# Attention in a five-layer fp32 kernel: another order for the subtraction, the query copies and the preparation of the next sequence

## What was changed

GpSimd subtracts for unit t+2 in step t where it did unit t+3. The queries of a group are set one head per engine and step: heads 0 (ScalarE) and 2 (GpSimd) in odd step t for group (t+5)/2, heads 1 and 3 in the next even step; the strips are freed after heads 1 and 3. Keys are set in the odd step. The norm, "T", "q" and "k" of a sequence are done two steps earlier (in the last two steps of the sequence two before it), "v" in step 1 where it was 3, and SyncE's order of stores and loads is written anew. The computation is the same.

```diff
@@ -1116,7 +1116,7 @@
         pd = S.count("a_prep_dve", NSEQ, ("q", "k", "v"))
         q_out, k_out, v_out = S.dma("a_q_stored", NSEQ, ("first", "second", "third", "last")), S.dma("a_k_stored", NSEQ, ("first", "second", "third", "last")), S.dma("a_v_stored", NSEQ)
         strip_in = [S.dma(f"a_strips{p}_in", NG // 2, ("k", "q")) for p in range(2)]
-        q_set, q_set2, k_set = S.count("a_queries_set", NG), S.count("a_queries_set_pool", NG), S.count("a_keys_set", NG)
+        q_set, q_set2, k_set = S.count("a_queries_set", NG, (0, 1)), S.count("a_queries_set_pool", NG, (2, 3)), S.count("a_keys_set", NG)
         v_in = [S.dma(f"a_values{p}_in", NSEQ // 2, ("low", "mid", "high")) for p in range(2)]
         sc_done, sm_done, max_done, sub_done = S.count("a_scores_done", NU * 2), S.count("a_masked", NU * 2), S.count("a_max_done", NU), S.count("a_less_max", NU)
         exp_done, turned, pT_done = S.count("a_exp_done", NU), S.count("a_p_turned", NU * 2), S.count("a_p_copied", NU * 2)
@@ -1250,8 +1250,8 @@
                 eng.wait_ge(q_out.sem, q_out.at(s, "last"))
                 eng.wait_ge(k_out.sem, k_out.at(s, "last"))
             if n >= 2:
-                eng.wait_ge(q_set.sem, q_set.at(n - 2))
-                eng.wait_ge(q_set2.sem, q_set2.at(n - 2))
+                eng.wait_ge(q_set.sem, q_set.at(n - 2, 1))
+                eng.wait_ge(q_set2.sem, q_set2.at(n - 2, 3))
                 eng.wait_ge(k_set.sem, k_set.at(n - 2))
             eng.dma_start(k_strips[n % 2][:], k_rows[s, heads].rearrange("r c d t -> (r c d) t")).then_inc(strip_in[n % 2].sem, 16)
             eng.dma_start(q_strips[n % 2][:], q_rows[s, heads].rearrange("r c d t -> (r c d) t")).then_inc(strip_in[n % 2].sem, 16)
@@ -1265,8 +1265,7 @@
             for r in heads:
                 p = slice(32 * r, 32 * r + 32)
                 dst, src = qd[n % RQ][p, :, r, :], q_strips[n % 2][p, :].rearrange("p (b q) -> p b q", q=QB)
-                x = copy(dst, src)
-            x.then_inc(q_set.sem if 0 in heads else q_set2.sem)
+                copy(dst, src).then_inc(q_set.sem if r < 2 else q_set2.sem)
 
         def set_keys(eng, n):
             if n < RQ:
@@ -1352,36 +1351,22 @@
             load_values(eng, 0)
             strips(eng, 0, 2)
             strips(eng, 0, 3)
-            for s in range(NSEQ):
-                u, more = s * GU, s + 1 < NSEQ
-                if s >= 1:
-                    store_out(eng, u - 2)
-                if more:
+            for t in range(NU + 2):
+                s, k = t // GU, t % GU
+                more = s + 1 < NSEQ
+                if k == (0 if s >= 1 else 1) and more:
                     store_queries(eng, s + 1)
-                if s >= 1:
-                    store_out(eng, u - 1)
-                if more:
                     store_keys(eng, s + 1)
-                store_out(eng, u)
-                if s >= 1:
-                    load_out(eng, s - 1)
-                if more:
                     strips(eng, s + 1, 0)
-                    strips(eng, s + 1, 1)
-                store_out(eng, u + 1)
-                if more:
+                if t >= 2:
+                    store_out(eng, t - 2)
+                if k == 2 and more:
                     store_values(eng, s + 1)
                     load_values(eng, s + 1)
-                store_out(eng, u + 2)
-                if more:
-                    strips(eng, s + 1, 2)
-                store_out(eng, u + 3)
-                store_out(eng, u + 4)
-                if more:
-                    strips(eng, s + 1, 3)
-                store_out(eng, u + 5)
-            store_out(eng, NU - 2)
-            store_out(eng, NU - 1)
+                if k in (3, 5, 6) and more:
+                    strips(eng, s + 1, {3: 1, 5: 2, 6: 3}[k])
+                if k == 2 and s >= 1:
+                    load_out(eng, s - 1)
             load_out(eng, NSEQ - 1)
 
         def less_max(eng, u):
@@ -1389,10 +1374,15 @@
             eng.wait_ge(max_done.sem, max_done.at(u))
             eng.tensor_tensor(X[:], X[:], M[:, :, None].to_broadcast([P, UB, KW]), ALU.subtract).then_inc(sub_done.sem)
 
+        def set_by_pool(eng, n, r, u):
+            eng.wait_ge(sub_done.sem, sub_done.at(u))
+            set_queries(eng, eng.tensor_copy, n, (r,))
+            eng.wait_ge(q_set2.sem, q_set2.at(n, r))
+
         def pool(eng):
             clear_group(eng, 1)
             set_queries(eng, eng.tensor_copy, 1, (2, 3))
-            eng.wait_ge(q_set2.sem, q_set2.at(1))
+            eng.wait_ge(q_set2.sem, q_set2.at(1, 3))
             for p in range(2):
                 eng.memset(vb[p][:, 0, :], 0.0)
                 eng.memset(vb[p][:, NB - 1, :], 0.0)
@@ -1400,25 +1390,36 @@
             x.then_inc(zeroed.sem)
             less_max(eng, 0)
             clear_group(eng, 2)
-            for u in range(1, AHEAD):
-                less_max(eng, u)
+            less_max(eng, 1)
             for t in range(NU):
                 s, k = t // GU, t % GU
-                if t + AHEAD < NU:
-                    less_max(eng, t + AHEAD)
-                if t % 2 == 0 and t + 4 < 2 * NG:
-                    eng.wait_ge(sub_done.sem, sub_done.at(t + AHEAD))
-                    set_queries(eng, eng.tensor_copy, t // 2 + 2, (2, 3))
-                    eng.wait_ge(q_set2.sem, q_set2.at(t // 2 + 2))
-                if k == GU - 3 and s + 2 < NSEQ:
+                if t + 2 < NU:
+                    less_max(eng, t + 2)
+                if t == 0:
+                    set_by_pool(eng, 2, 2, 2)
+                n, r = ((t + 5) // 2, 2) if t % 2 else (t // 2 + 2, 3)
+                if n < NG:
+                    set_by_pool(eng, n, r, t + 2)
+                if k == 4 and s + 2 < NSEQ:
                     norm_root(eng, s + 2)
                 if k == GU - 1 and 1 <= s < NSEQ:
                     norms.root(eng, s - 1)
-                if k == 1 and s + 1 < NSEQ:
+                if k == 0 and s >= 1 and s + 1 < NSEQ:
                     bias_out(eng, s + 1)
-
-
-        PLACES = ((("T",), (), ()), (("q",), (), ("k",)), ((), (), ()), (("v",), (), ()), ((), (), ()), (("op",), (), ()), ((), (), ()), ((), (), ()))
+                if t == 1:
+                    bias_out(eng, 1)
+
+
+        def prepared(t, place):
+            names = {(0, 0): "T", (1, 0): "q", (1, 2): "k", (2, 0): "v"} if t < 3 else {(6, 0): "T", (7, 0): "q", (7, 2): "k", (1, 0): "v"}
+            s = t // GU + (2 if t % GU >= 6 else 1)
+            name = names.get((t % GU, place))
+            return ((name, s),) if name and s < NSEQ else ()
+
+        def projected(t):
+            s = t // GU - 1
+            return (s,) if t % GU == 5 and 0 <= s < NSEQ - 1 else ()
+
         def project_pe(eng, s):
             eng.wait_ge(oT_ld.sem, oT_ld.at(s))
             if s + 2 < NSEQ:
@@ -1441,8 +1442,8 @@
             s, g, half = where(u)
             n = s * HG + g
             if half == 0 and c == 0:
-                eng.wait_ge(q_set.sem, q_set.at(n))
-                eng.wait_ge(q_set2.sem, q_set2.at(n))
+                eng.wait_ge(q_set.sem, q_set.at(n, 1))
+                eng.wait_ge(q_set2.sem, q_set2.at(n, 3))
                 eng.wait_ge(k_set.sem, k_set.at(n))
             if u >= 1:
                 eng.wait_ge(sm_done.sem, sm_done.at(2 * (u - 1) + c))
@@ -1538,11 +1539,10 @@
                     if 1 <= t <= NU and place == 2:
                         weigh(eng, t - 1, 0)
                         weigh(eng, t - 1, 1)
-                    for name in PLACES[k][place]:
-                        if name == "op" and 1 <= s < NSEQ:
-                            project_pe(eng, s - 1)
-                        if name != "op" and s + 1 < NSEQ:
-                            prep_pe(eng, s + 1, name)
+                    for name, seq in prepared(t, place):
+                        prep_pe(eng, seq, name)
+                    for seq in projected(t) if place == 0 else ():
+                        project_pe(eng, seq)
                 if t == NU - 1:
                     eng.wait_ge(pd.sem, pd.at(NSEQ - 1, "v"))
                     every(later["turn"](eng, 0))
@@ -1561,7 +1561,9 @@
                 s, k = t // GU, t % GU
                 if t + 1 < NU:
                     exps(eng, t + 1)
-                if k == GU - 1 and s + 2 < NSEQ:
+                if t == 0:
+                    set_queries(eng, eng.copy, 2, (0,))
+                if k == 5 and s + 2 < NSEQ:
                     norm_out(eng, s + 2)
                 for place in range(3):
                     if place == 1:
@@ -1569,11 +1571,11 @@
                         copy_p(eng, t, 1)
                     if place == 2 and t >= 2:
                         copy_out(eng, t - 2)
-                    for name in PLACES[k][place]:
-                        if name != "op" and s + 1 < NSEQ:
-                            prep_act(eng, s + 1, name)
-                if t % 2 == 0 and t + 4 < 2 * NG:
```

(23 more changed lines are left out.)

## The program it belongs to

```python
qkv = (x @ Wqkv.T + bqkv).reshape(B, S, 3, H, d).transpose(2, 0, 3, 1, 4)   # B=8, S=512, H=16, d=16
q, k, v = (qkv[0], qkv[1], qkv[2])
kp, vp = pad(k, 32 tokens each side), pad(v, 32 tokens each side)
scores = einsum('bhncd,bhnld->bhncl', qc, kb) / sqrt(d)
band = (j >= c) & (j < c + 64)                  # query i sees keys i-32 .. i+31
attn = softmax(where(band, scores, -inf))
o = einsum('bhncl,bhnld->bhncd', attn, vb)
x = x + (o @ Wout.T + bout)                     # input of attention is layernorm(x)
```

## The kernel as it stood

| | |
|---|---|
| time, 3 runs | 1940.8 us median (1937.64 to 1947.4) |
| profiled execution | 1944.51 us, its span 1942.8 us |
| TensorE granted clock, whole span | 0.928 of full speed |
| busy share of span | PE 87%, PEld 75%, DVE 67%, POOL 62%, ACT 55% |
| first and last start of a score matmul (L1451) | 1333.4 and 1701.2 us |
| L1451 matmul, min / median / max | 273 / 355 / 611 ns (512 of them) |
| one head's query copy (L1268), median | ACT 613 ns, POOL 613 ns |
| exponential, copy of the probabilities, copy of the output (ACT), one unit | 0.84, 1.06, 0.26 us |
| VectorE waits for the products (L1498) from 1390 to 1660 us | 41.5 us, 26 times |
| last key store, then the next strips issued (SyncE) | 1454.13 us (1.28 long), 1459.06 us |
| strips, median from issue to landing | k 3.1 us, q 3.8 us |

### Its profile

The page is one execution under the profiler, slowest core; times in us unless marked ns, Lnnn a source line. Parts: engine busy times, 40 slices in busy tenths (PEclk is TensorE's granted clock), DMA queues, the critical chain, the costliest instruction groups (busy, mean ns, idle before and its releaser), DMA issues. The chain is left out here.

```text
span 1942.8 us, 40247 instructions
## 1 busy us (share of the span) xinstructions
PE 1692.8 (87%) x14217; PEld 1452.9 (75%) x14217; DVE 1292.6 (67%) x2980; ACT 1076.6 (55%) x1947; POOL 1200.5 (62%) x1189
## 2 busy tenths in 40 slices
PE   7998998999999899886879999997777776789999
PEld 6887776778878778765668878886666666778887
DVE  2358988888888878889874374435555656546443
ACT  3476767667676576666645543434555555453442
POOL 4248786878878678798967164655444444325664
PEclk9999999999999899998899999997677778789999
DMA  5023333223323233222315011124444444301113
GB/s 145 1 85 103 117 97 102 92 89 115 102 97 112 78 117 97 94 90 80 98 39 147 6 50 38 47 74 147 113 121 123 112 117 134 85 24 43 45 49 103
DMA packets 141088, 171.22 MB, mean 88 GB/s; under 512 B 32246, under 2 KB 76316, under 8 KB 140892
## 3 DMA queue, kind: packets, MB, share of 16 engines
q1 hardware_dynamic: 133852, 153.06, 26.2%
q0 software_dynamic: 7040, 15.60, 2.5%
HBM read 116.30 MB, written 52.30 MB: 87 GB/s over the span
## 5 line engine op out<-in xcount | busy, mean ns | idle before, releaser
L833 POOL TENSOR_TENSOR db<-du_m,bt 128x512 f32<-128x512 f32 x256 | 329.1, 1287 | 117.2 <-DVE bank L838 116.5
L838 DVE TENSOR_TENSOR_SCAN bank<-bank,db 128x512 f32<-128x512 f32 x256 | 312.6, 1221 | 18.3 <-ACT bank L823 17.8
L864 POOL TENSOR_TENSOR y_m<-y_m,ph 128x512 f32<-128x512 f32 x240 | 313.3, 1306 | 1.9 <-DVE ph L853 1.9
L823 ACT ACTIVATE bank<-dt_m,a_neg 128x512 f32<-128x512 f32 x256 | 176.4, 689 | 85.6 <-DVE ph L853 78.9
L1390 POOL TENSOR_TENSOR s_a<-s_a,mx_a 128x768 f32<-128x768 f32 x64 | 94.0, 1471 | 183.0 <-DVE mx_a L1465 182.5
L1451 PE MATMUL bank<-kT_a,qd_a 128*128 128x96 f32 x512 | 97.5, 348 | 95.2 <-POOL qd_a L1268 88.7
L853 DVE TENSOR_TENSOR ph<-bank,ct 128x512 f32<-128x512 f32 x240 | 165.9, 691 | 9.4 <-POOL y_m L864 1.2
L1451 PEld LDWEIGHTS bank<-kT_a,qd_a 128*128 128x128 f32 x512 | 87.8, 257 | 102.3 <-issue 91.1
L1484 ACT COPY pT_a<-bank 96x512 f32<-96x512 f32 x128 | 71.5, 582 | 140.0 <-PE bank L1477 139.2
L1460 DVE SCALAR_TENSOR_TENSOR s_a<-bank,band_a 128x384 f32<-128x384 f32 x128 | 68.1, 552 | 66.4 <-PE bank L1451 65.9
L375 PEld LDWEIGHTS bank<-dn,hf2b 128*128 128x128 f32 x680 | 91.0, 196 | 16.0 <-DVE x_all L437 8.3
(11 more groups left out here) (475 smaller groups left out, 4827.4 us busy)
## 6 DMA issues: line engine op xcount, KB each, us to landing
bt<-bc_rows SPq DMA_DIRECT2D x128, 256.0 KB, 3.5
ct<-bc_rows SPq DMA_DIRECT2D x128, 256.0 KB, 3.4
sorted<-zero_row SPq DMA_DIRECT2D x64, 288.0 KB, 3.9
k_strips_a<-k_rows SPq DMA_DIRECT2D x32, 256.0 KB, 3.1
q_strips_a<-q_rows SPq DMA_DIRECT2D x32, 256.0 KB, 3.8
q_rows<-q_hi_a SPq DMA_DIRECT2D x16, 256.0 KB
q_rows<-q_lo_a SPq DMA_DIRECT2D x16, 256.0 KB
k_rows<-k_hi_a SPq DMA_DIRECT2D x16, 256.0 KB, 3.4
```

The lines of the kernel that those rows point to most:

```text
L823: eng.activation(DH[J % 2][:], dt[s % 2][:, j % NH, :], ACT.Exp, scale=a_neg[:, j % NH, j // NH:j // NH + 1]).then_inc(da_done.sem)
L833: eng.tensor_tensor(db[J % RD][:], du[s % 2][:, j % NH, :], bt[N % RB][:], ALU.mult).then_inc(db_done.sem)
L838: eng.tensor_tensor_scan(DH[J % 2][:], DH[J % 2][:], db[J % RD][:], 0.0, ALU.mult, ALU.add).then_inc(hs_done.sem)
L864: eng.tensor_tensor(y[s % 2][:, j % NH, :], y[s % 2][:, j % NH, :], ph[J % RP][:], ALU.add).then_inc(ys_done.sem)
```

## Expected

A loop through GpSimd was taken to bound attention at 5.8 us a unit. TensorE's 3.7 us plus ScalarE and SyncE waits stood behind an expected 4.4 to 4.5: 64 x 1.3 = 83 us saved, 1857 us, range 1832 to 1893.

## Measured

The kernel now needs 4.3% less time.

| | before | after |
|---|---|---|
| median of the runs | 1944.1 us (4 runs) | 1860.43 us (1857.83 to 1863.03, 4 runs) |
| profiled execution, its span | 1944.51, 1942.8 us | 1861.78, 1859.6 us |
| first and last start of a score matmul | 1333.4, 1701.2 us | 1332.4, 1617.2 us |
| attention (1333 to 1712; 1332 to 1632 us): TensorE busy, idle | 284.2, 94.8 us | 240.6, 59.4 us |
| granted clock in the same stretch | 0.74 | 0.87 |

The ratio is 0.9572, 95% interval 0.9537 to 0.9607: 83.7 us less. The score matmuls' stretch went from 367.8 to 284.8 us, 83.0 us less, so all of it is in attention; a unit takes 284.8 / 63 = 4.5 us where it took 5.8.

What follows compares the result with a forecast made beforehand.

Steps and rivals of the forecast that it cites:

- a loop through GpSimd: In attention's even steps: scores, mask, maximum, GpSimd's subtraction, query copies, next scores; TensorE idle 3.05 us, 65.7 us in 270.
- The idle time was paid twice: In attention, behind TensorE's wait for GpSimd: eight score matmuls take 1.91 us where they took 1.09 before it.
- half the heads are copied a step earlier: Query copies in attention: claimed, with the earlier maximum for the subtraction, to take the loop apart; no size of its own.
- the way to a slower kernel, 1955 us: Attention: next group's strips late behind key stores, TensorE idle for DMA as before, later output loads; chance of slower 0.03.
- 3.7 us a unit for TensorE's work at full clock: TensorE in attention: 1.09 + 1.06 + 0.74 us, 0.27 for the turned output, about 0.5 of projections.
- 0.25 for ScalarE's head copy: Head 1's copy, after ScalarE's other copies and just before the scores needing it: may leave 0.5 us every second step.
- about 0.2 for SyncE: SyncE's order where a new sequence's stores, strips, values and output load meet at a shorter step: 1 to 2 us a sequence.

## Afterwards

### Why the prediction was right

**The result.** I had forecast 1857 us (1832 to 1893), as a loop through GpSimd would open; it took 1860.4, 83.7 us less than before, all of it in attention. The main cause is that a loop was opened. In every second step GpSimd subtracted the maximum of the unit whose scores TensorE had just made, and only then copied the queries that TensorE's next scores needed, so TensorE stood 3 to 4 us there. With the subtraction taken one step later this wait is gone: over the stage TensorE waited 88.7 us for GpSimd's queries before and 4.1 after. With the subtraction's move alone undone in the changed kernel, the kernel took 1926.5 us.

**The idle time was paid twice, but not by a rule.** I had said that idle time costs again through slower matmuls, from score matmuls that took 1.91 us behind the wait and 1.09 ahead of it. In attention TensorE's idle time fell by 35 us (94.8 to 59.4) and its busy time, for the same matmuls, by 44 (284.2 to 240.6), as the granted clock went from 0.74 to 0.87. With useless matmuls in the gap, which filled about half of it, the old kernel took 18 us less (1927.8 us). But less idle time did not always bring a higher clock. With both heads copied in one step again TensorE stood 47.9 us in place of 59.4 and its clock was lower, 0.84 against 0.87. With SyncE's queue reordered and ScalarE's second head copied earlier (1817.5 us) it fell to 0.50 for 5 us, behind 24 us in which TensorE had been busy 22.6 and had no wait over 0.5 us. So the second price was read rightly here, and cannot be reckoned from the idle time alone. The Trainium skill (TensorE: Matmul & The Clock Gate, What's actually happening) has the clock as a gate between 1.2 and 2.4 GHz that activity opens; the trace agrees with the two levels, as the same score matmul takes 273 ns at the least and 611 at the most, but does not show what activity opens it.

**What the prediction left out: the keys.** The prediction gave no term to the copy of the keys, moved by the same change from the even to the odd step. Put back alone it costs 40 us (1900.7 us): as soon as GpSimd is no longer the last, VectorE's copy is, and TensorE waits up to 3.2 us for it. So the loop took two moves, not one, to open: the subtraction alone on the old kernel gave 24 us (1921.5), with the keys 48 (1895.8).

**What it credited wrongly: the split of the queries.** The step "half the heads are copied a step earlier" was counted as part of the opening. With both heads again in one step the kernel took 1858.2 us, the same. Over the stage TensorE then stood 35.1 us for ScalarE's copies in place of 25.0 and 3.9 us for the output's load in place of 21.1, and was busy 252.1 us in place of 240.6 at the lower clock: these cancel, and the split as such gave nothing.

**What it took for a risk only: the preparation.** I had it as a load on SyncE and as the way to a slower kernel, 1955 us, with strips late and TensorE idle as long as before. GpSimd did wait for strips, 24.8 us in 270, but TensorE hardly waited for GpSimd. Alone on the old kernel the earlier preparation does nothing (1942.6 us), yet without it the changed kernel takes 1899.4: GpSimd then stands some 8 us a sequence for the next sequence's strips and 31.6 us in 5 times for a norm whose statistics are not made, and TensorE 54.8 us for GpSimd in 270. It is the condition under which a shorter step holds; which half of it, the strips or the norm, no run separates.

**The sizes, and the luck in them.** The terms I named added up to 3.7 us a unit for TensorE's work at full clock, 0.25 for ScalarE's head copy and about 0.2 for SyncE, 4.15; I said 4.4 to 4.5 without naming the rest. Measured were 4.5: TensorE busy 3.6 and idle 0.9 (227.1 and 57.9 us over 63 units). The two waits were sized too small: 0.9 us on average and up to 1.3 at a head copy where I had 0.5, and 3.2 us a sequence for the output's load (22.4 us in 7) where I had 1 to 2. TensorE's work was sized too large. With SyncE's queue reordered so that no load stands in front of others the kernel took 1822.1 us, 3.86 us a unit; TensorE was busy 3.3 of them (208.3 us) at a clock of 0.94 where the changed kernel had 0.87. So the work at full clock is about 3.3 us a unit, not 3.7, and in the changed kernel the lower clock, for which the sum had no term, made up for most of that. The mechanism was right; that the total came within 4 us is luck, from errors that cancel.

**Not settled.** Undone one at a time the subtraction, the keys and the preparation cost 66, 40 and 39 us, together more than the 83.7 they give: they are conditions of each other, and no share of the gain belongs to any one. Why the output's load comes in time when both heads are copied in one step is not shown; that SyncE's queue sets its time was shown by reordering the queue in the changed kernel alone. What makes TensorE's clock fall behind nearly full stretches is open too, and the clocks compared here are from one profiled execution of each kernel.

### What to carry to other kernels

Where several engines set up one operand each for the next piece of work, find all copies that stand right before their use. Opening the loop of the last one can bring up the next: here the subtraction alone gave 24 us and with the key copy moved too 48, while splitting the query copies gave nothing. So test each. When the step gets shorter, count again how many steps the loads and stores of the next block take, for what was just in time at the old step is late at the new one. And in a queue that one engine issues in order, put nothing that has to wait for its own store in front of a load that others need: moving three such loads was worth 38 us here, moving one ahead of the others nothing. Idle time saved is not yet time won: look at the granted clock and at TensorE's busy time for the same matmuls as well.

### What the runs showed of the hardware

**A VectorE copy beside GpSimd.** The 128x512 copy from fp32 to fp32r takes 0.42 us with no GpSimd work beside it. Where it starts during GpSimd's subtraction it ends 0.27 to 0.29 us after the subtraction does, in 54 of the 55 such copies of three kernels (the one before, the changed one, and that with the keys in the even step), so it takes the longer the earlier it starts, up to 1.54 us; the 55th starts 0.06 us before the subtraction's end and takes its 0.42. The one copy that starts first, by 0.17 us, is not held up and takes 0.42. Moving the copy by one step took its median from 1298 to 487 ns, which I had not counted. The Trainium skill (SBUF — State Buffer, Who interferes with whom) says that VectorE and GpSimd take a shared pair of ports in turn, each for a whole instruction; these durations agree with the waiting, though only 0.28 us of the copy's 0.42 come behind the subtraction. The mask beside GpSimd showed no such change: its 128 instructions take 522 to 558 ns each in the changed kernel.

**DMA had room.** With SyncE's queue reordered, at 170 GB/s and a share of 0.60, the strips of keys and queries landed 3.2 and 4.1 us after issue (median), against 3.1 and 3.8 in the kernel before at 119 GB/s (both 1385 to 1585 us): late strips were mainly issued late, not carried slowly.
